# Graph aggregation and masked attention on one core: half-width steps with the low parts in place, and POOL taking half of the roundings

**Profiler page.** The page is one execution under the profiler, slowest core; times in us unless marked ns, Lnnn a source line. Parts: engine busy times, 40 slices in busy tenths (PEclk is TensorE's granted clock), DMA queues, the critical chain, the costliest instruction groups (busy, mean ns, idle before and its releaser), DMA issues.

```text
span 764.1 us, 11805 instructions
## 1 busy us (share of the span) xinstructions
PE 680.4 (89%) x3752; PEld 581.6 (76%) x3752; DVE 569.1 (74%) x973; ACT 499.9 (65%) x563; POOL 135.7 (18%) x279
## 2 busy tenths in 40 slices
PE   2058989879899798999999999999999999999997
PEld 1046868768687587777777888998799999998986
DVE  6839889879798897998989757788665555555553
ACT  3898899978899888899985326565543333333332
POOL 6120200202102002020011136644100000000000
PEclk9999999989999989999999999999999999999999
DMA  8997899978898897899957012235214242424220
GB/s 318 420 385 294 317 364 359 349 302 341 317 369 338 350 346 297 328 374 345 353 184 296 6 42 70 98 97 193 97 56 139 69 138 69 138 69 136 72 83 18
DMA packets 37504, 170.72 MB, mean 223 GB/s; under 512 B 3495, under 2 KB 23112, under 8 KB 23112
## 3 DMA queue, kind: packets, MB, share of 16 engines
q1 hardware_dynamic: 33416, 111.33, 38.4%
q0 software_dynamic: 4032, 58.72, 20.4%
HBM read 163.74 MB, written 6.29 MB: 223 GB/s over the span
## 4 chain that ended last, share of the span: by engine, by line
PE 53%; issue 20%; ACT 14%; DVE 6%; POOL 5%; DMA 1%; ACTq 1%; DVEq 1%; POOLq 0%; SPq 0%
PE ps L346 16%; PE ps L348 16%; PE ps L347 16%; ACT row L665 4%; PE ps L1464 4%; ACT ahi L674 3%; ACT row L659 3%; ACT gf L682 2%; DVE aggT L1060 1%; DVE mn L947 1%; POOL xc L612 1%; POOL pw L535 1%; ACT Ghi L685 1%; DVE cmp L898 1%; DMA xc<-in_x_dram 1%
## 5 line engine op out<-in xcount | busy, mean ns | idle before, releaser
L346 PE MATMUL ps<-ahi,Ghi 128*128 128x512 f32 x512 | 206.9, 404 | 59.8 <-DVE aggT L1060 31.8
L347 PE MATMUL ps<-alo,Ghi 128*128 128x512 f32 x512 | 204.8, 400 | 0.0
L348 PE MATMUL ps<-ahi,Glo 128*128 128x512 f32 x512 | 204.6, 400 | 0.0
L970 DVE TENSOR_TENSOR alo<-raw,ahi 128x1024 fp32r<-128x1024 f32 x128 | 153.8, 1225 | 36.4 <-ACT ahi L674 29.7
L346 PEld LDWEIGHTS ps<-ahi,Ghi 128*128 128x128 f32 x512 | 99.6, 194 | 87.3 <-issue 66.7
L674 ACT ACTIVATE ahi<-raw 128x1024 fp32r<-128x1024 f32 x128 | 130.8, 1050 | 47.1 <-PE ps L348 47.0
L659 ACT ACTIVATE row<-row 128x4096 f32<-128x4096 f32 x32 | 115.7, 3614 | 11.9 <-DMA row<-in_adj_dram 10.8
L348 PEld LDWEIGHTS ps<-ahi,Glo 128*128 128x128 f32 x512 | 99.4, 194 | 21.6
L347 PEld LDWEIGHTS ps<-alo,Ghi 128*128 128x128 f32 x512 | 99.6, 195 | 20.6
L853 ACT ACTIVATE PTh<-ps 128x512 fp32r<-128x512 f32 x64 | 38.2, 599 | 96.3 <-PE ps L1464 96.3
L665 ACT ACTIVATE row<-row,nboff 128x4096 f32<-128x4096 f32 (+1 forms) x32 | 91.3, 2854 | 13.3 <-POOL nboff L551 13.3
(11 more groups left out here) (154 smaller groups left out, 1101.1 us busy)
## 6 DMA issues: line engine op xcount, KB each, us to landing
raw<-in_adjT_dram SPq DMA_DIRECT2D x64, 1024.0 KB, 8.8
row<-in_adj_dram POOLq DMA_DIRECT2D x28, 2048.0 KB, 9.4
adjr<-in_adj_dram SPq DMA_DIRECT2D x16, 1024.0 KB, 5.2
row<-in_adj_dram SPq DMA_DIRECT2D x4, 2048.0 KB, 17.2
xg<-in_x_dram SPq DMA_DIRECT2D x16, 256.0 KB, 6.4
xc<-in_x_dram SPq DMA_DIRECT2D x8, 512.0 KB, 3.8
out_dram<-x SPq DMA_DIRECT2D x4, 512.0 KB, 2.8
x_scratch<-x SPq DMA_DIRECT2D x4, 512.0 KB, 5.0
```

The costliest lines, as they stand in the source:

```text
L346: e.matmul(o, lh, rh, start=first, stop=False)
L347: e.matmul(o, lh, rl, start=False, stop=False)
L348: return e.matmul(o, ll, rh, start=False, stop=last)
L970: dve.tensor_tensor(alo[c % 2][:, t, :], raw[c % 4][:, t, :], ahi[c % 2][:, t, :].bitcast(F32), ALU.subtract).then_inc(split_lo, 1)
```

**Starting point.**

| what | before |
|---|---|
| time, median of 3 | 765.25 us (763.91 to 767.57) |
| profiled execution, its own time | 765.85 us |
| its span | 764.1 us |
| mean granted clock of TensorE | 0.982 |
| PE busy | 680.4 us (89%) |
| DVE busy | 569.1 us (74%) |
| ACT busy | 499.9 us (65%) |
| POOL busy | 135.7 us (18%) |
| one 128x1024 fp32 addition on POOL (L612) | 2.396 us |
| one row-tile load (2 MB), issue to landing | 9.4 us |
| moved by DMA over the span | 170.72 MB |

**Reference program.**

```python
# x [4096, 256], adj [4096, 4096]; 32 graphs of 64 nodes cover nodes 0 to 2047, all later nodes are one graph
h   = relu(layernorm(x))
dis = (adj.sum(axis=1) + 1e-8) ** -0.5
x   = x + (dis[:, None] * adj * dis[None, :] @ h) @ W.T + b
h   = relu(layernorm(x))
mask   = graph_id[:, None] == graph_id[None, :]
q, k, v = h @ Wq.T + bq, h @ Wk.T + bk, h @ Wv.T + bv
scores = (where(mask, q @ k.T / 16, 0) + adj + adj) * where(mask, 1.0, -1e6)
x   = x + (softmax(scores) * mask) @ v
```

**Change tried.** The 64 steps are now sweeps of one row tile by 2048 columns, over all eight PSUM banks; four row tiles (two in the first two groups) are accumulated in PSUM before DVE reads the banks. The low part overwrites the loaded adjacency (`alo` lies on `raw`, six buffers), the high part has three. Odd sweeps are rounded by POOL with a copy, even ones by ACT; all low parts come from DVE. The loops are unrolled and features are made by row tile: layernorm and relu on POOL, scaling by `dis` with the rounding on ACT. Row tiles come in three buffers instead of four, and ACT issues their loads (all but the first three). For 15 of the 16 upper row tiles the least entry and the exponential sum over the lower columns move to the attention tiles, on a second load of that half row (1 MB). The mask setup covers half of the columns, the first two row tiles are loaded by halves, and aggT isn't zeroed. The part for inputs with other graph boundaries is changed too; it doesn't run on this input.

```diff
-GRP = 4
+GRP = 2
 GROUPS = TILES // GRP
-CW = 512
+CW = 2048
 CHUNKS = N // CW
 STEPS = GROUPS * CHUNKS
-CT = CW // P
+QW = 512
+NQ = N // QW
+CT = QW // P
...
+GS = (2, 2, 4, 4, 4, 4, 4, 4, 4)
+XR = 4
+XGROUPS = TILES // XR
+SWEEPS = 2 * TILES
+TAIL = SWEEPS - NQ
+RING_A = 3
+RING_G = 8
+RAWS = 6
+ROWPOS = (0, 1, 3, 4, 7, 8, 9, 10, 12, 13) + tuple(2 * r - 5 for r in range(10, 24)) + (43, 45, 46, 48, 50, 51, 53, 54)
...
+def hi_on_pool(w):
+    return w % 2 == 1
...
+        raw = [sb(f"raw{i}", [P, CW], F32) for i in range(RAWS)]
+        alo = [sb(f"alo{i}", [P, CW], F32R, regW + 4 * CW * i) for i in range(RAWS)]
+        ahi = [sb(f"ahi{i}", [P, CW], F32R) for i in range(RING_A)]
+        Ghi = sb("Ghi", [P, RING_G, D], F32R)
+        Glo = sb("Glo", [P, RING_G, D], F32R)
...
+        row = [sb(f"row{i}", [P, N], F32) for i in range(3)]
+        xg = [sb(f"xg{i}", [P, XR, D], F32) for i in range(2)]
+        gf = [sb(f"gf{i}", [P, D], F32) for i in range(2)]
...
+            def load_raw(w):
+                if w >= RAWS:
+                    sp.wait_ge(sweep_done, w - RAWS + 1)
+                if w < TAIL:
+                    r, sc = SWEEP[w][0], SWEEP[w][1]
+                    block_rows = (r // 2 * CHUNKS + sc) * P
+                    sp.dma_start(raw[w % RAWS][:, :], adjT[block_rows:block_rows + P, r % 2 * CW:r % 2 * CW + CW])\
+                      .then_inc(raw_loaded[w % RAWS], 16)
+                    return
...
+            def load_off(p):
+                if p >= 3:
+                    sp.wait_ge(offexp_done, p - 2)
+                sp.dma_start(offr[(p - 1) % 2][:, :], adj[upper_rows(p), 0:HALF]).then_inc(off_loaded[(p - 1) % 2], 16)
...
+            def features(r):
+                m, b = r // XR, r % XR
+                if r >= 2:
+                    pool.wait_ge(g_lo, r - 1)
+                pool.tensor_scalar(gf[r % 2][:, :], xg[m % 2][:, b, :], hs[m % 2][:, 0, b:b + 1],
+                                   hs[m % 2][:, 1, b:b + 1], ALU.mult, ALU.add).then_inc(gf_link, 1)
+                pool.wait_ge(gf_link, r + 1)
+                pool.tensor_scalar(gf[r % 2][:, :], gf[r % 2][:, :], 0.0, None, ALU.max).then_inc(gf_done, 1)
+            def degree(r):
+                t, n = tile_of(r), r + min(r, 2)
+                pool.wait_ge(rowsum_done, r + 1)
+                if r < 2:
+                    pool.wait_ge(rowsum_upper, r + 1)
+                    pool.tensor_tensor(deg[:, col(t)], deg[:, col(t)], degb[:, col(r)], ALU.add).then_inc(deg_link, 1)
+                    n += 1
+                    pool.wait_ge(deg_link, n)
+                pool.tensor_tensor(deg[:, col(t)], deg[:, col(t)], epsdeg[:, 0:1], ALU.add).then_inc(deg_link, 1)
+                pool.wait_ge(deg_link, n + 1)
+                pool.tensor_tensor(dis[:, col(t)], deg[:, col(t)], mhalf[:, 0:1], ALU.pow).then_inc(dis_done, 1)
+            def split(w):
+                pool.wait_ge(raw_loaded[w % RAWS], raw_count(w))
+                if w >= RING_A:
+                    pool.wait_ge(sweep_done, w - RING_A + 1)
+                pool.tensor_copy(ahi[w % RING_A][:, :], raw[w % RAWS][:, :]).then_inc(hi_pool, 1)
...
+            def rowsum(r):
+                t = tile_of(r)
+                if r < 2:
+                    act.wait_ge(row_half[2 * r], 16)
+                    part = row_of(r)[:, 0:HALF]
                 else:
...
+                    row_ready(act, r)
+                    part = row_of(r)[:, :]
+                act.activation(part, part, ACT.Copy, accum_out=deg[:, col(t)]).then_inc(rowsum_done, 1)
+            def exp_row(r):
+                t = tile_of(r)
+                act.wait_ge(nb_done, EXP_ORDER.index(r) + 1)
+                part = row_of(r)[:, 0:HALF if r % 2 else N]
+                act.activation(part, part, ACT.Exp, bias=nboff[:, col(t)], scale=-OFF, accum_out=zz[:, 1, col(t)])\
+                   .then_inc(exp_done, 1)
+            def load_row(r):
+                if r % 2:
+                    act.wait_ge(rowsum_done, r - 1)
+                    if r == 3:
+                        act.wait_ge(rowsum_upper, 2)
+                    if r - 2 == EARLY:
+                        act.wait_ge(exp_done, EXP_ORDER.index(EARLY) + 1)
                 else:
...
+                    act.wait_ge(exp_done, EXP_ORDER.index(r - 4) + 1)
+                act.dma_start(row_of(r)[:, :], adj[rows_of(tile_of(r)), :])\
+                   .then_inc(row_loaded[2 if r % 2 else r // 2 % 2], 16)
+            def split(w, part=slice(0, CW)):
+                act.wait_ge(raw_loaded[w % RAWS], raw_count(w))
+                if w >= RING_A:
+                    act.wait_ge(sweep_done, w - RING_A + 1)
+                act.activation(ahi[w % RING_A][:, part], raw[w % RAWS][:, part], ACT.Copy).then_inc(hi_act, 1)
+            def scaled(r):
+                act.wait_ge(dis_done, r + 1)
+                act.wait_ge(gf_done, r + 1)
+                if r >= RING_G:
+                    act.wait_ge(sweep_done, LAST_USE[r - RING_G] + 1)
+                act.activation(Ghi[:, r % RING_G, :], gf[r % 2][:, :], ACT.Copy, scale=dis[:, col(tile_of(r))])\
+                   .then_inc(g_hi, 1)
...
+            for w in range(SWEEPS + 2):
+                if w == 0:
+                    rowsum(0)
+                    for k in range(4):
+                        act.wait_ge(gid_full, k + 1)
+                        act.activation(gidrow[:, QW * k:QW * k + QW], ps[4 + k][:, :], ACT.Copy)\
+                           .then_inc(gid_copied_act, 1)
+                if w == 0:
+                    split(0, slice(0, HALF // 2))
+                    scaled(0)
+                    split(0, slice(HALF // 2, HALF))
+                elif w < SWEEPS and not hi_on_pool(w):
+                    split(w)
+                if w in LOAD_AT:
+                    load_row(LOAD_AT[w])
+                if w > 0 and w in ROW_AT:
+                    rowsum(ROW_AT[w])
+                if w > 2 and w - 1 in ROW_AT:
+                    scaled(ROW_AT[w - 1])
+                if w == 1:
+                    scaled(1)
+                if w in EXP_AT:
+                    exp_row(EXP_AT[w])
...
+            def off_row(p):
+                t = HT + UPPER[p]
+                act.wait_ge(offnb_done, p)
+                part = offr[(p - 1) % 2][:, :]
+                act.activation(part, part, ACT.Exp, bias=nboff[:, col(t)], scale=-OFF, accum_out=zz[:, 1, col(t)])\
+                   .then_inc(offexp_done, 1)
...
+            def split(w, part=slice(0, CW), n=0):
+                if hi_on_pool(w):
+                    dve.wait_ge(hi_pool, hi_rank(w))
+                else:
+                    dve.wait_ge(hi_act, n or hi_rank(w))
+                dve.tensor_tensor(alo[w % RAWS][:, part], raw[w % RAWS][:, part],
+                                  ahi[w % RING_A][:, part].bitcast(F32), ALU.subtract).then_inc(lo_dve, 1)
+            def scaled(r):
+                dve.wait_ge(g_hi, r + 1)
+                dve.scalar_tensor_tensor(out=Glo[:, r % RING_G, :], in0=gf[r % 2][:, :],
+                                         scalar=dis[:, col(tile_of(r))], in1=Ghi[:, r % RING_G, :].bitcast(F32),
+                                         op0=ALU.mult, op1=ALU.subtract).then_inc(g_lo, 1)
...
+            def least_first(r):
+                t = tile_of(r)
+                dve.wait_ge(rowsum_done, r + 1)
+                if r == 0:
+                    dve.wait_ge(rowsum_upper, 1)
+                dve.tensor_scalar(penn[:, t, :], gidrow[:, P * t:P * t + P], gidcol[:, col(t)], -BIG / 2,
+                                  ALU.not_equal, ALU.mult).then_inc(penn_done, 1)
+                dve.wait_ge(penn_done, t + 1)
+                own = row_of(r)[:, P * t:P * t + P]
+                dve.scalar_tensor_tensor(out=own, in0=penn[:, t, :], scalar=BIG / 2, in1=own, op0=ALU.add, op1=ALU.add)\
+                   .then_inc(masked, 1)
+                dve.wait_ge(masked, t + 1)
+                dve.tensor_reduce(mn[:, col(t)], row_of(r)[:, 0:HALF], AX_X, ALU.min)
+            def least_second(r):
+                t = tile_of(r)
+                n = EXP_ORDER.index(r)
+                dve.tensor_reduce(mnb[:, col(t)], row_of(r)[:, HALF:N], AX_X, ALU.min).then_inc(mn_done, 1)
+                dve.wait_ge(mn_done, n + 1)
+                dve.tensor_scalar(nboff[:, col(t)], mn[:, col(t)], mnb[:, col(t)], OFF, ALU.min, ALU.mult)\
+                   .then_inc(nb_done, 1)
...
+            def gather(v):
+                r, sc, qi, first, last = SWEEP[v]
+                if not last:
+                    return
+                for j in range(8):
+                    if j == 7:
+                        dve.wait_ge(sweep_done, v + 1)
                     else:
...
+                        dve.wait_ge(unit_done, unit_count(v, j))
+                    lo = CW * sc + QW * (j // 2)
+                    dst = aggT[:, j % 2, lo:lo + QW]
+                    if qi < 2:
```

(214 more changed lines are left out.)

852 lines of the change are left out of this document (382 added, 470 removed).

**Estimate beforehand.** It took TensorE (353 us) and DMA (357 us) to bound the aggregation, with DVE at about 310 us; 765 before, minus 62 for the earlier aggregation end, plus 6 in attention, gave 709 us, range 692 to 738.

**Outcome.** The kernel now needs 6.9% more time.

The changed kernel takes 818.24 us (median; 815.51 to 823.11) against 765.53 us before: ratio 1.0694, 95% interval 1.0635 to 1.0753. It is slower by 53 us, where 709 was forecast. The profiled execution has a span of 815.1 us, 51.0 more than before.

A forecast was written before the change was run, and what follows sets the result against it.

The forecast's parts named there:

- First matmul at about 20 us instead of 47: Kernel start: half the mask setup, one row tile's half sum and one small pow chain let TensorE start near 20 us.
- Fewer minima and exponentials: Aggregation: DVE loses fifteen half-row minima of 2.28 us, ACT fifteen exponentials of 1.99 us and half the roundings.
- DVE 310 us of work in a 355 us stage: Aggregation: DVE keeps about 310 us, mostly 128 low parts of 1.22 us and 144 additions of 0.679 us.
- DMA and TensorE 353 to 357: Aggregation: 1536 matmuls take 353 us at full clock; moving about 139 MB at 390 GB/s takes 357 us.
- the end at 382 us: End of the aggregation, from about 444 us before: 62 us less.
- tight hand-overs: Aggregation: assumed, with the start, in putting its end at 382 us.
- DMA at 390 GB/s is nearly the limit: Aggregation loads: 0.85 busy at 332 GB/s before, so about 390 GB/s is all DMA has.
- POOL's copy takes 5 us at most and fits: Odd steps: POOL's 2048-column copy, twice the width of its 2.4 us additions, fits in the 11 us of two steps.
- The strongest way to be slower: Before attention: low parts of 4 us or waiting, DVE over 400 us, 786 us in all; slower had chance 0.06.
- Fifteen minima and exponentials in attention cost 6 us: Attention tiles: the moved minima and exponentials delay PSUM reads, fifteen times 0.4 us, 6 us given back.
- priced all matmuls at the upper level: Aggregation: matmuls taken at about 0.230 us each at full clock, 353 us for all 1536.

**Why the prediction was wrong.**

The main cause of the 53 us: in the aggregation the work for TensorE now hangs on a ring of hand-overs between in-order engines, and PE idled 93.7 us there instead of 31.9. POOL rounds an odd step only behind the degree of a row tile, which waits for ACT's row sum, which waits for a load; DVE adds the PSUM banks only behind the low part that waits for that rounding; ACT's next rounding and row sum stand behind an exponential that waits for DVE's minimum. One ordinary turn took 24.6 us where four steps hold 21.8 us of matmuls; that ate the gain, for before four steps had taken 25.3 us. The loss itself lay in the long turns (45.1 us the longest): for two row tiles the load is issued only in the step that sums them, and TensorE stopped for 21.5 and 14.6 us behind them.

That it is order and placement, not amount, is shown for the total: with DVE adding first, the exponential one step later and all roundings on ACT, and the same work as the changed kernel, it took 765.2 us, ratio 0.9988 to the kernel before. It came back by shorter ordinary turns (20.6 to 22.1 us instead of 24.6); two of 39.8 and 36.2 us were still there. What the two late loads cost by themselves is read from the traces and was not tried.

- *First matmul at about 20 us instead of 47.* It came at 17.1. But the adjacency of the fourth step landed only at 38 us, and by 100 us the lead over the kernel before was 23 matmuls (215 against 192), some 5 us.
- *Fewer minima and exponentials, so every engine has room: DVE 310 us of work in a 355 us stage, DMA and TensorE 353 to 357, hence the end at 382 us with "tight hand-overs".* This is the step that failed. The work was summed per engine, and start and waiting together got some 25 us; the stage ended at 496 us, with 94 us of waiting on PE. The ring could have been followed through the program orders: its pieces add up to some 24 us whatever each engine's total is. Taking 67 us of minima off DVE gave only 21 us; moving the additions ahead of the low part, with no work less, gave 31. The 310 us were a wrong sum besides: the low parts (128 of 1.22 us), the 144 additions of 0.679 and the 33 half-row minima of 2.28 that stay in the stage already make 329, and DVE was busy 359.
- *DMA at 390 GB/s is nearly the limit.* It ran at 284 in the stage. With the row tiles loaded to half the kernel still took 812.3 us. The limit that stood behind the sum was not reached.
- *POOL's copy takes 5 us at most and fits.* It takes 1.90 us, far less; its cost is its place. It stood behind degrees, which waited 127.0 us in all for row sums, and DVE waited 81.2 us for the copies. The Trainium skill, page "GPSIMD Engine Reference", section "Elementwise — side-by-side cycle accounting", says "For k ≤ 2 the body is RD/WR-port-bound at 1.03 cyc/elem" and puts an addition of two inputs at about 2.6; an estimate from the first figure and the page's 1.2 GHz is 1.76 us for 2048 elements of one input. The trace agrees (1.90 us with what is fixed per instruction).
- *The strongest way to be slower: POOL and DVE disturb each other, low parts of 4 us.* The outcome was on that side, but not by that way: low parts took 2.29 us in the changed kernel, less than two halves before (2.44). The disturbance is real, mostly at POOL's cost (features 1.84 us on average, 0.56 alone), and it hit DVE more often once POOL's rounding was put ahead of its degree: beside such copies 0.48 us instructions took 2.1, and with POOL rounding first and DVE adding first it took 794.7 us, where DVE adding first alone took 786.9.
- *Fifteen minima and exponentials in attention cost 6 us.* Measured: the attention tiles took 199.2 instead of 192.4 us, 6.8 us. Right.
- The clock of TensorE was granted at 0.91 in the stage instead of 0.97; the same matmuls kept PE busy 11.7 us longer. Stretches behind long waits ran at the lower level, 1.2 GHz (0.43 us from one matmul to the next, 0.23 at 2.4 GHz), so idle time cost again. The forecast priced all matmuls at the upper level.

What stays open: with all roundings on ACT neither DVE's order nor the exponential's move was tried alone, so their shares of the last 40 us (805.7 to 765.2) are not known. No run issued the two late loads earlier or gave the row tiles their fourth buffer back, so what that alone would give is not known either, and no run shows what would have to go for the forecast 709 us. In the fastest kernel PE still idles 55 us of 430, 23 of them in the same two stops, and its chain has row loads of 13 to 15 us that come late.

**What to carry to other kernels.**

When work moves between in-order engines, add up each closed ring of waits through their program orders, not only each engine's load: a ring longer than the matmuls it feeds sets the pace though every engine has slack. Then look for the single turns that are longer: here a load issued in the same step as its first use, at two places, stopped TensorE for 36 us. Put what the matmuls need (roundings, freeing PSUM banks) ahead of side work that may wait for a load, on each engine. Cutting one link shows only the next ring, so gains of single moves do not add; here two together gave 8 us less than one of them, with POOL's copies and DVE's instructions waiting for each other.

**What the runs showed of the hardware.**

- POOL's 128x2048 fp32 copy with rounding took 1.90 us, much as ACT's (1.91), while POOL's 128x1024 addition took 2.4 us: one input against two.
- Beside DVE instructions with two SBUF inputs POOL's instructions wait for the whole of them, and the other way round: a feature instruction of 0.56 us took 2.67 us beside one subtraction and, with DVE adding first, 4.80 us beside two in a row; three DVE subtractions for weights, 1.88 us before, took 7.51 us with POOL's copy and additions beside them.
